# Whole and half expert tiles in turn, early batches finished in buffers of their own, and a new instruction order

## The diff under test

Within each set, whole and half tiles now alternate until the whole ones run out. In layer 1 this leaves no tail in batches 0 to 4 (16 whole, 15 half) and seven half tiles at the end of batches 5 to 7 (8 whole, 15 half). Batches 0 to 4 and 6 are finished in the buffers yy, ain and zr, which the first layer's combination used before; batches 5 and 7 use yy2, ain2 and zr2, which share memory with the dense part. A load into the first group waits for the combination and for the batch's own shared-expert store instead of for the whole dense part. The assumed durations, the priorities and a term for the overlap of neighbouring instructions are new, so the order on every engine is made anew. The diff, cut to its core:

```diff
--- before.py
+++ after.py
@@ -44,8 +44,18 @@
 NTILE = [n // CH + E - 1 - f for n, f in zip(PAIRS, NFULL)]
 MAXT = max(NTILE)
 ROWS_Y = [n + (2 * E - 1) * 2 * CH for n in PAIRS]
-TILES = [(q, t) for q in range(NQ) for t in range(NTILE[q])]
-BASE = [TILES.index((q, 0)) for q in range(NQ)]
+
+TILES = [(q, t) for q in range(NQ) for t in sorted(range(NTILE[q]), key=lambda t: (t, 0) if t < NFULL[q] else (t - NFULL[q], 1))]
+NUMBER = {i: u for u, i in enumerate(TILES)}
+BASE = [min(u for (p, _), u in NUMBER.items() if p == q) for q in range(NQ)]
+LAST = [[t for p, t in TILES if p == q][-1] for q in range(NQ)]
+
+
+END_BUFFER = {}
+for _b in range(B):
+    _k = int(SET_OF[1][_b] == NQ - 1 and (_b - SETS[-1][0]) % 2 == 0)
+    _before = [b for b in END_BUFFER if END_BUFFER[b][0] == _k]
+    END_BUFFER[_b] = _k, len(_before), _before[-1] if _before else None
 XW = 130
...
-        "LX": "SP 1.4", "LW0": "SP 1.8", "LW1": "SP 3.2", "X0": "PE .62 ACT .78 DVE .25", "E0u": "PE 1.95 ACT 1.4", "E0d": "PE 2 DVE .78 POOL 4.75",
...
+        "LX": "SP .9", "LW0": "SP 1.2", "LW1": "SP 2.6", "X0": "PE .6 ACT .77 DVE .22", "E0u": "PE 1.88 ACT 1.26", "E0d": "PE 1.95 DVE .76 POOL 4.75",
...
-PULL = {"start": 26.57, "rows": 4120.92, "late": 245.6, "rest": -1202.64, "norm": -866.48, "route": 1948.18,
...
+PULL = {"start": 1347.09, "rows": 5879.88, "late": 2956.44, "rest": -3247.26, "norm": 65.25, "route": 1263.36,
...
+OVERLAP = {"PE": 0.2, "DVE": 0.09, "ACT": 0.11, "POOL": 0.0}
...
-        fin += [("FS", (b,))] + ([("FU", (b - 1,))] if b else [])
+        done = [s for s, _ in fin].count("FU")
+        fin += [("FU", (k,)) for k in range(done, END_BUFFER[b][2] + 1 if END_BUFFER[b][1] else done)] + [("FS", (b,))]
+        done = [s for s, _ in fin].count("FU")
+        fin += [("FU", (k,)) for k in range(done, b)]
...
-        out = [(("E1d", (h1, NTILE[h1] - 1)), "POOL")] + ([(("FS", (b - 2,)), "DVE")] if b >= 2 else [])
-        out += [(("D1", (B - 1, 1)), "DVE"), (("SS", (B - 1, 0)), "SP"), (("SS", (B - 1, 1)), "SP")]
+        out = [(("E1d", (h1, LAST[h1])), "POOL")] + ([(("FS", (END_BUFFER[b][2],)), "DVE")] if END_BUFFER[b][1] else [])
+        last = B - 1 if END_BUFFER[b][:2] == (1, 0) else b
+        out += [(("CS", (B - 1,)), "DVE"), (("D1", (last, 1)), "DVE"), (("SS", (last, 0)), "SP"), (("SS", (last, 1)), "SP")]
     elif s == "FS":
-        out = [(("YF", i), "SP")] + ([(("FU", (b - 2,)), "DVE")] if b >= 2 and e == "DVE" else [])
+        out = [(("YF", i), "SP"), (("CX", (B - 1,)), "DVE"), (("LS", i), "DVE")]
+        out += [(("FU", (END_BUFFER[b][2],)), "DVE")] if END_BUFFER[b][1] and e == "DVE" else []
+    elif on == ("FU", "DVE"):
+        out = [(("D1", (b, 1)), "DVE"), (("L3", i), "ACT")]
...
-            dma = max(dma, at + 0.1) + us
-            end = dma + 2.0
+            dma = max(dma, at + 0.6) + us
+            end = dma + 1.8
...
-            free[e] = at + us
+            free[e] = at + us - OVERLAP[e]
...
                     q = SET_OF[1][b]
                     if b == SETS[q][0]:
                         outputs_done(sp, q)
-                    if b == 0:
-                        for c in range(NC):
-                            sp.wait_ge(sh_out[c], 16 * B)
+                    k, n, before = END_BUFFER[b]
+                    if n == 0 and k == 0:
+                        sp.wait_ge(f_ready, B)
+                    elif n == 0:
                         read_out(sp, "D1", (B - 1, 1))
-                    if b >= 2:
-                        sp.wait_ge(fy_ready, b - 1)
-                    yt, at = ((yy[:, :, 0:2 * P], ain), (yy2[:], ain2))[b % 2]
-                    sp.dma_start(yt, yv[q][b - SETS[q][0]]).then_inc(yy_in[b % 2], 16)
-                    sp.dma_start(flat(at[:]), shd[b]).then_inc(yy_in[b % 2], 16)
+                    for c in range(NC):
+                        sp.wait_ge(sh_out[c], 16 * (B if k and n == 0 else b + 1))
+                    if n:
+                        sp.wait_ge(fy_ready, before + 1)
+                    yt, at = ((yy[:, :, 0:2 * P], ain), (yy2[:], ain2))[k]
+                    sp.dma_start(yt, yv[q][b - SETS[q][0]]).then_inc(yy_in[k], 16)
+                    sp.dma_start(flat(at[:]), shd[b]).then_inc(yy_in[k], 16)
...
-                    u, w = BASE[q] + t, (YW, P)[q // NSETS]
+                    u, w = NUMBER[q, t], (YW, P)[q // NSETS]
                     read_out(pool, s, i, len(banks_of(s, i)) - 1)
+                    pool.wait_ge(idx_ready, u + 1)
                     for j in range(rows_of(q, t) // P):
                         g.indirect_dma_start(ys[q], bass.IndirectOffsetOnAxis(ap=yidx[:, u % 4, j:j + 1], axis=0),
                                              yo[:, u % 2, j, 0:w], None).then_inc(ysd[u % 2], 16)
...
-                    dve.wait_ge(yy_in[b % 2], (32 * B if b % 2 == 0 else 0) + 32 * (b // 2 + 1))
-                    if b >= 2:
-                        dve.wait_ge(fx_ready, b - 1)
+                    q, n, before = END_BUFFER[b]
+                    y, a, z = ((yy, ain, zr), (yy2, ain2, zr2))[q]
+                    dve.wait_ge(yy_in[q], 32 * (n + 1) + (0 if q else 32 * B))
+                    if n:
+                        dve.wait_ge(fx_ready, before + 1)
                     for k, t in enumerate(tiles_of(b)):
                         ins = v.scalar_tensor_tensor(out=z[:, k, :], in0=y[:, k, P:2 * P], scalar=w1[:, 1, t:t + 1],
```

More of the change, by code:

```diff
@@ L102 @@
         "XF": "SP 10", "XI": "SP 2.8", "GE": "SP 3.5", "WR": "SP 8",
[14 rows of a table removed]
-HALF = {"X0": "PE .31 ACT .45 DVE .25", "E0u": "PE 1 ACT .9", "E0d": "PE 1.05 DVE .45 POOL 2.4",
-        "X1": "PE .31 ACT .36 DVE .7", "E1u": "PE 1.6 ACT .9 DVE .9", "E1d": "PE 1.05 DVE .4 POOL 2.4"}
[14 rows of a table added]
+HALF = {"LX": "SP .5", "X0": "PE .38 ACT .56 DVE .22", "E0u": "PE 1.03 ACT .84", "E0d": "PE 1.06 DVE .43 POOL 2.3",
+        "X1": "PE .38 ACT .38 DVE .55", "E1u": "PE 1.62 ACT .84 DVE .87", "E1d": "PE 1.06 DVE .42 POOL 2.3"}
 HALF = {s: tuple(zip(w.split()[::2], map(float, w.split()[1::2]))) for s, w in HALF.items()}
@@ L136 @@
 ENGINES = ("PE", "DVE", "ACT", "POOL", "SP")
-PULL = {"start": 26.57, "rows": 4120.92, "late": 245.6, "rest": -1202.64, "norm": -866.48, "route": 1948.18,
[L139 to L143, removed]
+PULL = {"start": 1347.09, "rows": 5879.88, "late": 2956.44, "rest": -3247.26, "norm": 65.25, "route": 1263.36,
+        "prep": 3706.5, "split": 3797.29, "att": 313.01, "mlp": 318.97, "lambda": -3975.62, "gamma": -525.07,
+        "again": 174.95, "dot": 405.55, "spill": 541.01, "tails": -1652.65, "tables": -3728.13, "weights": 1329.87,
+        "lx": -7048.68, "lw": -3735.57, "x": -1751.66, "up": 1812.61, "down": -14.48, "load1": -9477.48,
+        "yl": 266.89, "comb": -2677.46, "turn": -2386.19, "rank": -1841.57, "lru": -1517.72, "mlp1": -1114.24,
+        "shared": 3723.2, "yf": 10816.8, "fin": -6813.38, "out": 6724.72}
+OVERLAP = {"PE": 0.2, "DVE": 0.09, "ACT": 0.11, "POOL": 0.0}
 LINKS = []
@@ L310, in needs @@
     elif on == ("YL", "SP"):
-        out = [(("WL", (0,)), "SP"), (("E0d", (h, NTILE[h] - 1)), "POOL")] + ([(("CS", (b - 1,)), "DVE")] if b else [])
+        out = [(("WL", (0,)), "SP"), (("E0d", (h, LAST[h])), "POOL")] + ([(("CS", (b - 1,)), "DVE")] if b else [])
     elif on == ("CA", "DVE"):
@@ L890, in load_rows @@
             def load_rows(q, t):
-                u = BASE[q] + t
-                if t == 0:
+                u = NUMBER[q, t]
+                if u == BASE[q]:
                     sp.wait_ge(x_fill[q], 16 * (E + 1))
@@ L903, in load_weights @@
             def load_weights(q, t):
-                u, layer = BASE[q] + t, q // NSETS
+                u, layer = NUMBER[q, t], q // NSETS
                 if u == 0:
@@ L1439, in _ @@
                 elif s in ("X0", "X1"):
-                    u = BASE[i[0]] + i[1]
+                    u = NUMBER[i]
                     pe.wait_ge(xg_in[u % XR], 16 * (u // XR + 1))
@@ L1741, in _ @@
                     b = i[0]
-                    y = (yy, yy2)[b % 2]
-                    act.wait_ge(yy_in[b % 2], (32 * B if b % 2 == 0 else 0) + 32 * (b // 2 + 1))
+                    k, n, _ = END_BUFFER[b]
+                    y = (yy, yy2)[k]
+                    act.wait_ge(yy_in[k], 32 * (n + 1) + (0 if k else 32 * B))
                     for k, t in enumerate(tiles_of(b)):
@@ L1749, in _ @@
                     act.wait_ge(fy_ready, b + 1)
-                    z = (zr, zr2)[b % 2]
+                    z = (zr, zr2)[END_BUFFER[b][0]]
                     a_(z[:], z[:], ACT.Silu).then_inc(fy_silu, 1)
@@ L2210, in _ @@
                 elif s in ("E0d", "E1d"):
-                    layer, u = i[0] // NSETS, BASE[i[0]] + i[1]
+                    layer, u = i[0] // NSETS, NUMBER[i]
                     dve.wait_ge(ew_in[u % ER], 16 * (u // ER + 1))
@@ L2341, in _ @@
                     b = i[0]
-                    y, a, z = ((yy, ain, zr), (yy2, ain2, zr2))[b % 2]
```

(5 more changed lines are left out.)

## What the kernel has to compute

```python
# layer 0 experts, then the gated mix
topw, topi = jax.lax.top_k(xn @ moe_gate_w + moe_gate_b, 2)
h  = gelu(einsum('bsd,edh->ebsh', xn, ew1) + eb1)
eo = einsum('ebsh,ehd->ebsd', h, ew2) + eb2
...
# layer 1 experts (routed n = 8, shared n = 2)
p1 = einsum('btd,ndh->nbth', x, w1) + b1
p2 = einsum('btd,ndh->nbth', x, w2) + b2
y  = einsum('nbth,nhd->nbtd', silu(p1) * p2, w3) + b3
```

## Where the time went without the edit

| what | value |
|---|---|
| median time of 3 runs | 1253.52 us (1249.2 to 1255.35) |
| time of the profiled execution | 1250.35 us |
| span of its instructions | 1248.2 us |
| TensorE matmul busy | 1027.7 us (82%) |
| VectorE busy | 818.7 us (66%) |
| ScalarE busy | 687.9 us (55%) |
| GpSimd busy | 634.5 us (51%) |
| mean granted TensorE clock | 0.915 |
| data moved by DMA | 190.16 MB, 152 GB/s mean |

### One profiled run, no edit

The page is one execution under the profiler, slowest core; times in us unless marked ns, Lnnn a source line. Parts: engine busy times, 40 slices in busy tenths (PEclk is TensorE's granted clock), DMA queues, the critical chain, the costliest instruction groups (busy, mean ns, idle before and its releaser), DMA issues.

```text
span 1248.2 us, 21654 instructions
## 1 busy us (share of the span) xinstructions
PE 1027.7 (82%) x6457; PEld 892.5 (71%) x6457; DVE 818.7 (66%) x2614; ACT 687.9 (55%) x1308; POOL 634.5 (51%) x811
## 2 busy tenths in 40 slices
PE   5769678797988987889789999888999999899640
PEld 5668567685877876567678888677888898788630
DVE  6999899534964641578484788876454757454566
ACT  5452836764434674678686667453644555434443
POOL 0553707777777734665634623405666446555230
PEclk9799789799888998999899998889999999999775
DMA  9821256444443337664431322515754455757957
GB/s 321 176 79 59 96 170 170 122 128 130 130 114 90 88 86 232 209 203 119 149 100 54 107 77 95 196 54 179 232 166 126 126 153 165 234 159 231 343 190 235
DMA packets 114460, 190.16 MB, mean 152 GB/s; under 512 B 18009, under 2 KB 75369, under 8 KB 113641
## 3 DMA queue, kind: packets, MB, share of 16 engines
q1 hardware_dynamic: 96168, 151.18, 40.6%
q0 software_dynamic: 18176, 37.60, 8.6%
HBM read 130.93 MB, written 68.40 MB: 160 GB/s over the span
## 4 chain that ended last, share of the span: by engine, by line
PE 29%; DVE 12%; DMA 8%; POOL 6%; issue 5%; ACT 2%; SPq 1%; DVEq 0%; POOLq 0%; ACTq 0%
PE bank L1266 12%; PE bank L1256 4%; PE bank L1257 4%; PE bank L1258 4%; POOL xs L1016 4%; DMA ew<-wall 3%; DMA ys<-yo,yidx 2%; POOL ys L1239 2%; DVE zr L2257 2%; PE bank L1453 1%; DVE zr L2347 1%; PE bank L1497 1%; DVE hid L2329 1%; PE bank L1444 1%; DMA xg<-xs 1%
## 5 line engine op out<-in xcount | busy, mean ns | idle before, releaser
L1239 POOL DMA_INDIRECT ys<-yo,yidx x312 | 303.3, 972 | 326.9 <-DVE yo L2225 154.0
L1016 POOL DMA_INDIRECT xs<-zp,sli x256 | 257.3, 1005 | 235.7 <-DVE sli L1829 160.7
L1266 PEld LDWEIGHTS bank<-ew,hid 128*128 128x128 f32 x1248 | 158.5, 201 | 26.8 <-ACT hid L1666 14.5
L1266 PE MATMUL bank<-ew,hid 128*128 128x129 f32 (+1 forms) x1248 | 164.3, 285 | 15.7 <-ACT hid L1666 10.4
L1266 PE MATMUL bank<-lf,hid 128*128 128x128 f32 x1024 | 128.6, 287 | 3.6 <-DVE hid L2329 2.9
L1266 PEld LDWEIGHTS bank<-lf,hid 128*128 128x128 f32 x1024 | 125.6, 203 | 7.5 <-issue 4.4
L1675 ACT ACTIVATE hid<-bank,ew 128x256 f32<-128x256 f32 (+1 forms) x108 | 59.1, 568 | 99.4 <-PE bank L1258 79.9
L2220 DVE TENSOR_TENSOR yo<-bank,ew 128x258 f32<-128x258 f32 x78 | 31.6, 423 | 107.9 <-PE bank L1266 59.3
L1256 PE MATMUL bank<-xhi,ew 128*128 128x256 f32 (+1 forms) x216 | 79.1, 366 | 23.8 <-DVE hid L2208 14.8
L1453 PE MATMUL bank<-xt,ew 128*128 128x256 f32 (+1 forms) x216 | 80.1, 504 | 14.5 <-DVE pause L2234 7.0
L1256 PE MATMUL bank<-thi,wr 128*128 128x512 f32 x160 | 75.9, 474 | 5.8 <-DVE hid L2329 4.8
(11 more groups left out here) (369 smaller groups left out, 2438.5 us busy)
## 6 DMA issues: line engine op xcount, KB each, us to landing
ew<-wall SPq DMA_DIRECT2D x54, 706.0 KB
ew<-wall SPq DMA_DIRECT2D x54, 322.5 KB
xg<-xs SPq DMA_DIRECT2D x48, 260.0 KB, 3.4
yy<-ys SPq DMA_DIRECT2D x8, 1032.0 KB, 5.8
yy<-ys SPq DMA_DIRECT2D x8, 1024.0 KB, 6.5
xg<-xs SPq DMA_DIRECT2D x60, 130.0 KB, 3.1
ys<-yo,yidx POOLq DMA_INDIRECT x312
xs<-sel_in SPq DMA_DIRECT2D x32, 130.0 KB, 3.0
```

The source lines that it names most:

```text
L1016: g.indirect_dma_start(xs[SET_OF[layer][b]], bass.IndirectOffsetOnAxis(ap=sli[:, c, t:t + 1], axis=0), zp[:, n % ZR, k, :], None).then_inc ...
L1239: g.indirect_dma_start(ys[q], bass.IndirectOffsetOnAxis(ap=yidx[:, u % 4, j:j + 1], axis=0), yo[:, u % 2, j, 0:w], None).then_inc(ysd[u % ...
L1266: ins = mm(bank[:, o * n:(o + 1) * n], hid[:, h, j * P:(j + 1) * P], w(k), start=(k == 0), stop=(k == len(slots) - 1))
```

## Expected

TensorE was taken to set the pace almost to the end, then starve behind late finishes after 1150 us. From 1253.5 us, 16 of 22 idle us were taken off and zero put on new orders: 1237 us, range 1217 to 1255.

## On the chip

Slower: a run takes 0.74% more time than it did.

The changed kernel takes 1261.36 us (median of 6 runs, 1253.31 to 1263.53) against 1250.09 us for the kernel before in the same comparison; the ratio is 1.0074 with a 95% interval of 1.0038 to 1.011. It is slower by about 9 us (0.0074 x 1250), where 16 us of gain had been forecast. The profiled execution (span 1251.2 us, against 1248.2 us before) is the fastest of the six, so its trace holds only 3.0 us of the loss.

What follows compares the result with a forecast made beforehand.

Steps and rivals of the forecast that it cites:

- TensorE sets the pace almost to the end: Close of the program: TensorE busy 47.18 of 50 us from 1100 to 1150 us, starving only afterwards.
- the idle 22 us after 1150 us: TensorE's last 60 us to about 1210 hold about 38 us of work; at best the 22 us idle disappear.
- the 16 us: Gain counted on out of the 22 us of idle TensorE, since seven half tiles still stand last.
- The loads of batches 0 to 4 move ahead of 1150 us: Loads and VectorE work of these finishes move to where DMA was at 0.66 and VectorE about half busy.
- all eight loads met the last half tiles: Kernel before: no layer-1 read-back before 1157.1 us, so all eight meet the last half tiles, DMA 0.94 busy.
- Whole and half tiles in turn thin out the weight loads: Tile order: alternating thins out the run of half tiles, each with a full weight load; no separate size given.
- The close behind the last tile stays: From 1210 us to the load at 1217.65 and last VectorE step at 1243.38; three batches remain either way.
- Zero for the new orders of the first 1150 us: New priorities reorder the earlier 1150 us: zero put on that, with some 12 us either way.
- The strongest way to a slower kernel: Early finishes make VectorE wait for loads while TensorE has full work: about 1270 us; chance of slower 0.13.
- 32 us: Price of VectorE waiting for loads: five batches at some 6.5 us each, against 16 gained.

## Review

### Why the prediction was wrong

The prediction was 1237 us, with a gain of 16 us; the kernel took 1261.36 us against 1250.09 us, a ratio of 1.0074 [1.0038, 1.011].

The main cause of the slowdown is the new tile order on two output buffers and four index slots. With four output buffers and eight index slots for the last set (batches 5 to 7), all orders kept, the kernel took 1250.65 us, level with the kernel before (ratio 1.0009 [0.9981, 1.0037]); with whole tiles first in that set it took 1252.1 us (1.0028 [1.0001, 1.0055]). With whole and half tiles in turn, all whole tiles of the set use the same buffer, and a whole tile's rows can be written there only when those of the whole tile ahead have landed in DRAM. A pair of tiles took 12.9 us. From 1050 to 1217 us VectorE waited 25.0 us for landed rows, against 14.9 us in the kernel before and 5.2 us with four buffers.

How the order turns into time is in part argued. With whole tiles first these waits came to 27.1 us and most of the loss went all the same, and in the changed kernel the three longest pairs, 14.7 to 16.1 us, held 0.23 us of them. Which of buffers and slots counts is not shown, and neither is whether four buffers would make the order of before faster as well.

The traces hold a second part. The last set's first scatter came 6.9 us later than before (1089.9 against 1083.0 us), and from there to the last scatter, the stretch below, it took 128.0 us against 131.9 us, only 3.9 us less. With four buffers the set started as late (1090.0 us), and a stretch of 122.2 us made up for it. No run took the late start away.

Step by step:

- "TensorE sets the pace almost to the end" and the idle 22 us after 1150 us are the finishes' doing: this is the step that failed, and the 16 us hung on it. With all finishes moved behind the last tile (one run), the last scatter came at 1212.2 us, against 1217.9 us in the changed kernel and 1214.9 us before, and TensorE was still busy only 41.66 of 75 us from 1150 to 1225 us. In the stretch of the last set TensorE was busy 102.2 of 132 us before and 88.3 of 128 us in the changed kernel (granted clock 0.90 and 0.87), and the tiles came hardly faster. A chain, more than TensorE, sets when the last tile is through: load of rows and weights, up, down, scatter, landing, buffer free, with finishes between. TensorE's other work is not free to it: with dense work put back between the last tiles TensorE was busy 46.88 of 50 us from 1050 us on, the stretch grew to 134.6 us and the kernel took 1261.82 us.
- The loads of batches 0 to 4 move ahead of 1150 us, into time when DMA and VectorE have room: the first moved from 1157.1 to 1091.1 us. It freed little, the 3.9 us of the stretch. Nor had all eight loads met the last half tiles before: three of them were issued at 1217.2 us or later, behind the last scatter at 1214.9 us.
- Whole and half tiles in turn thin out the weight loads and so help: the wrong sign. From 1050 to 1217 us TensorE's wait for weights was 7.2 us, and 7.3 us before, while its wait for tile rows rose from 5.5 to 16.8 us. The 14.9 us of waits for landed rows were in the trace of the kernel before, and the prediction put no price on them. One round trip of a buffer in the changed kernel: scatter and landing from 1089.91 to 1100.04 us, and 1.9 us to the next whole tile's first scatter at 1101.92 us.
- The close behind the last tile stays: right, 33.3 us from the last scatter's start to the end in both traces.
- Zero for the new orders of the first 1150 us: not separated. The last set's first scatter came 6.9 us later, although the last routing scatter started 9.9 us earlier (1049.2 against 1059.1 us). Seven tiles of the set ahead, four of them whole, then still had to be scattered, where before it was five half tiles. The last dense step, at 1050.4 us where it was at 1156.3 us, cost nothing that putting the last batch's share back would have returned.
- The strongest way to a slower kernel, finishes that make VectorE wait for loads, 32 us: its price was too high for the order made here. Taking all finishes out shortened the last set's stretch by 11.3 us, and ScalarE waited 4.1 us for their loads in the changed kernel. In the orders of before, with early finishes placed by hand, it was real: 1266.3 us against 1250.53 us, ScalarE waiting 19.1 us for loads with the tiles behind it.

The profiled execution of the changed kernel is its fastest, and its span is 3.0 us over that of before; with four buffers the profiled span was 5.8 us below the changed kernel's, while the medians differ by 10.7 us. The traces show where the time goes, and only part of how much. The Trainium skill, on the page Perfetto Trace Analysis, section Optimization Strategy, says that the same gap repeating on the engine that should be saturated can mean too few buffers for the next tile. The traces agree in part: with two more buffers and four more index slots the loss went, but GpSimd's waits for the next tile's output only fell from 66.9 to 62.2 us.

### What to carry to other kernels

Before an order of large and small tiles is changed, count the round trip of each rotating buffer (write, transfer, landing, free) for the sequence that falls on it: with two buffers and tiles that alternate in size, all large ones share the same buffer. A TensorE that is busy 47 of 50 us with two streams of work says little about the pace of one of them; move one stream away and see whether the other gets faster. Work put between tiles on engines with fixed orders can hold up the tiles when its loads are late. Where a set of work starts and how long it takes are two numbers; compare both before and after.

### What the runs showed of the hardware

A scatter of 128 rows on GpSimd takes 0.96 us and is followed by 0.30 us of issue, 1.26 us in all, so a whole tile holds GpSimd for 5 us. How long it then took to land varied with the traffic. The last scatter of the kernel, started at 1217.92 us, had landed 2.25 us after its start by the chain; from 1217 to 1221 us the DMA share was 0.11. A whole tile's last scatter, started at 1093.71 us, was seen as landed by VectorE only at 1100.04 us, 6.3 us after its start; from 1094 to 1100 us the DMA share was 1.02. The Trainium skill, on the page DMA: Bandwidth & Descriptors, section Anatomy of one DMA — SWDGE (gpsimd) path, gives a fixed cost of about 2 us, most of it until the last byte is confirmed as landed. The 2.25 us agree, and the 6.3 us in the busy stretch are far above it.
